# Four places in the hand-written order of ScalarE's and VectorE's work: low parts of a context tile, one weight rounding, two ternary quarters

## The chip, the cores and the metric

One Trainium2 chip; the same program runs on all 8 cores, each on two of the 16 sequences, with no exchange between them. The metric is device time in microseconds of the slowest core, median of the runs shown.

## The reference

One layer over `x` (16 x 64 x 512), with a context `ctx` of 16 x 1601 x 512:

```python
x = x + xattn(layernorm(x), ctx, ctx, mask)     # 16 heads of 32, 64 queries on 1601 keys
x = x + attn(layernorm(x))                      # self-attention, reshaped heads, rotary gain
x = x + ffn(layernorm(x))                       # bitlinear
def _weight_quant(w):
    scale = 1.0 / clip(mean(abs(w)), 1e-05)
    return clip(round(w * scale), -1.0, 1.0) / scale
def _bitlinear(x, w): return einsum('bsi,oi->bso', _act_quant(x), _weight_quant(w))
def ffn(x): return _bitlinear(silu(_bitlinear(x, w_gate)) * _bitlinear(x, w_up), w_down)
```

What matters here: keys and values are projections of the whole context (1601 rows for each of two sequences), softmax runs over 1601 keys, and the weights of the feed-forward layer are made ternary on the chip, which needs their mean first. Each of `w_gate`, `w_up`, `w_down` is handled in four quarters of 128 x 2048.

## The kernel before

The engines each run their own list of instructions, with semaphores written by hand. The cross-attention is done in four phases `(b, s)`: sequence `b`, half `s` of the heads. For each phase the table `PHASES` (L100) gives one sequence of steps, which PE (TensorE), ACT (ScalarE) and DVE (VectorE) walk through in that order, each doing only its own share of a step. An engine never goes past a step whose wait isn't met. Steps that matter:

- `fill n`: PE projects one piece of keys or values (twelve matmuls in three products of high and low parts, since each float32 operand is split into `_hi` and `_lo`) into one of three PSUM banks; ACT or DVE, by `ON_VECTOR`, empties it (`empty`, L651). Fill `n` waits until fill `n - 3` is emptied. A fill of keys for `c` tile `j` waits for that tile's high and low parts.
- `tile j`: ACT writes the two halves of the high part of a context tile (`act_tile`), DVE the two low parts (`dve_tile`, L817) from it.
- `scores n`: PE multiplies queries and a quarter of the keys for four heads; DVE adds the mask and takes the running minimum (`dve_cap`, L839), four instructions for a block. PE starts block `n` when all four of block `n - 1` are done.
- `exp i`: ACT takes the exponential of one head's row (L708), DVE inverts the sum and multiplies (`dve_normalise`, L843).
- `turn i`: PE transposes that row block in 13 pieces (`pe_turn`, L403), ACT copies the first eight chunks out of PSUM and DVE the rest (`lay`, L677) into `probT`. PE's turn `i` waits for row `i` normalised and for both copies of turn `i - 1`.
- `round n` and `ternary n`: quarter `n` of the first two weights. GpSimd (POOL) scales it in place (`pool_ternary`, L1122); then either ACT rounds it (`act_round`, L752) and DVE clamps it in one pass, or DVE does it all in two passes (`dve_ternary`, L970; L982 and L984). Quarters 5, 6 and 7 are of the second kind. They are wanted only by the feed-forward layer at the end.
- `key weights`, `value weights`: ACT writes the high parts of later projection weights into rooms that quarters 7 and 6 were read from, and waits for those to be rounded.
- `weigh`, `late`: PE multiplies `probT` with the values.

SP's queue issues the loads in one list. The raw quarters 3 to 7 share two rooms, `keys` (3, 5, 7) and `first` (4, 6): `load_raw(n)` (L1172) waits until the quarter before it in that room has been rounded, and behind it in the queue stand two biases and the projection weights `aw_k`, `aw_q`, later `aw_xo` and `aw_v`.

Of the kernel before, what the change touches and what calls it, by code (L numbers as in the profile page):

```python
# [64 lines left out]
for _b in range(B):  # L65
    for _half in range(2):
# [35 lines left out]
             ("scores", 2), ("value low", 0), ("fill", 12), ("gate sum", 3), ("scores", 3), ("exp", 0), ("fill", 13), ("exp", 1),  # L102
             ("fill", 14), ("turn", 0), ("exp", 2), ("fill", 15), ("turn", 1), ("exp", 3), ("fill", 16), ("turn", 2),
             ("fill", 17), ("turn", 3), ("fill", 18)],
    (0, 1): [("total", 0), ("scores", 0), ("fill", 19), ("scores", 1), ("fill", 20), ("fill", 21), ("tile", 0),
             ("scores", 2), ("fill", 22), ("scores", 3), ("exp", 0), ("fill", 23), ("exp", 1), ("fill", 24), ("turn", 0),
             ("exp", 2), ("weigh", (0, 7)), ("tile", 1), ("fill", 25), ("turn", 1), ("exp", 3), ("fill", 26), ("turn", 2),
             ("fill", 27), ("turn", 3), ("fill", 28), ("tile", 2), ("fill", 29), ("weigh", (7, CH)),
# [2 lines left out]
    (1, 0): [("scores", 0), ("fill", 34), ("up sum", 0), ("fill", 35), ("scores", 1), ("up sum", 1), ("mean", 0), ("fill", 36),  # L111
             ("up sum", 2), ("scores", 2), ("fill", 37), ("fill", 38), ("scores", 3), ("exp", 0), ("fill", 39), ("exp", 1),
             ("up sum", 3), ("fill", 40), ("turn", 0), ("exp", 2), ("fill", 41), ("round", 0), ("turn", 1), ("exp", 3),
             ("fill", 42), ("round", 1), ("turn", 2), ("ternary", 0), ("fill", 43), ("turn", 3), ("round", 2), ("ternary", 1),
             ("fill", 44)],
    (1, 1): [("scores", 0), ("total", 1), ("fill", 45), ("mean", 1), ("scores", 1), ("fill", 46), ("round", 3), ("scores", 2),
             ("fill", 47), ("scores", 3), ("exp", 0), ("fill", 48), ("exp", 1), ("round", 4), ("ternary", 2), ("fill", 49),
             ("turn", 0), ("exp", 2), ("ternary", 5), ("fill", 50), ("turn", 1), ("exp", 3), ("ternary", 6), ("fill", 51),
             ("turn", 2), ("ternary", 3), ("ternary", 4), ("fill", 52), ("turn", 3), ("root table", 0), ("ternary", 7),
             ("fill", 53), ("weigh", (0, 7)), ("key weights", 0), ("centre rows", 0), ("fill", 54), ("fill", 55),  # L120
             ("late", (0, 8)), ("centre", 0), ("fill", 56), ("value weights", 0), ("fill", 57), ("weigh", (7, 12)),
             ("late", (8, 12)), ("weigh", (LAST, CH)), ("outputs", 0), ("late", (LAST, CH)), ("outputs", 1)],
# [1333 lines left out]
```

How the kernel before makes its waits and increments, by code:

```python
        def split_products(pe, psum, pairs, ready=None, halves=range(2)):  # L339
            n = len(pairs) // 2
            for half in halves:
                if ready:
                    pe.wait_ge(c_hi_ready, ready + half)
                for i, (lh, ll, rh, rl) in enumerate(pairs[n * half:n * half + n]):
                    pe.matmul(psum, lh, rh, start=(half == 0 and i == 0), stop=False)
                    pe.matmul(psum, ll, rh, start=False, stop=False)
                if ready:
                    pe.wait_ge(c_lo_ready, ready + half)
                for i, (lh, ll, rh, rl) in enumerate(pairs[n * half:n * half + n]):
                    last = pe.matmul(psum, lh, rl, start=False, stop=(half == 1 and i == n - 1))
            return last
# [5 lines left out]
        def pe_fill(pe, n, halves=range(2)):  # L358
            kind, b, j, i = FILLS[n]
            if n >= FILL_BANKS:
                for e, count in emptied_through([n - FILL_BANKS]):
                    pe.wait_ge(emptied[e], count)
            if kind == "k":
                if n in (0, NK):
                    pe.wait_ge(wk_lo_ready, 3 if n else halves[0] + 1)
# [4 lines left out]
            else:  # L371
                if (b, i) == (0, 0):
                    pe.wait_ge(wv_lo_ready, 1)
                m, off = chunk_rows(i), (i - TILE_C0[j]) * P
# [6 lines left out]
        def pe_scores(pe, b, s, n):  # L381
            ph = 2 * b + s
            if n == 0 and ph == 0:
                pe.wait_ge(q_ready, 1)
                pe.wait_ge(pads_ready, 1)
            elif n == 0:
```

## Time and profile before

| | before |
|---|---|
| median of 3 runs | 280.66 us (280.05 to 281.73) |
| the profiled execution's time | 279.73 us |
| its span, slowest core (core 2) | 277.9 us |
| spans of the eight cores | 272.0 to 277.9 us |
| PE busy | 256.7 us (92%) |
| DVE, ACT, POOL busy | 163.8, 146.6, 49.3 us |
| phase (0,1) on core 2 | from about 71 us |
| phase (1,0) on core 2 | from about 128 us |
| phase (1,1) on core 2 | from about 163 us |

Rows of a timeline read: start, duration (us), engine, line, operation, output <- input, shapes, count; in brackets the idle time of the engine before it and what ended it. Rows of waits read: the waiting engine and line, who released it, idle time in all, times, the longest. Ends of PE's matmuls are modelled. Without a core named, a row is of core 2.

### The profile page before, as it was taken

To read this page: it belongs to the slowest core of one execution; us is meant where nothing else is said; L and a number is where in the kernel's file an instruction comes from. 1 tells how busy PE (TensorE), PEld (TensorE's weight loads), DVE (VectorE), ACT (ScalarE), POOL (GpSimd) and SP (SyncE) were. 2 spreads that over 40 slices of the span, in tenths; PEclk is the share of its full clock that TensorE was granted. 3 is DMA by queue.
4 is the path that set the end of the run, shared out by engine and by line. 5 is a ranking of instruction groups with operands and counts; after the bars stand their busy time and mean duration, and the time that the engine had idled before them with its cause. 6 is when DMAs were issued, how large, how long until landed. Compare 5 with 4: busy or idle time off the path is not lost.

```text
span 277.9 us, 5724 instructions; the slowest of 8 cores (272.0 to 277.9 us)
## 1 busy us (share of the span) xinstructions
PE 256.7 (92%) x2417; PEld 195.8 (70%) x2417; DVE 163.8 (59%) x357; ACT 146.6 (53%) x185; POOL 49.3 (18%) x44
## 2 busy tenths in 40 slices
PE   6599999999999999999999899997899899399986
PEld 2488876798676887987778776686687688275335
DVE  0366657854348572525674556669933478379592
ACT  2477385894124573602759953585430638532831
POOL 1000210000000000000023202324251490690010
PEclk9799999999999999999999999999999999959999
DMA  6999983002003040308994033647908497420001
GB/s 158 302 322 221 363 264 144 0 0 57 21 15 138 2 151 2 97 2 328 283 298 145 8 98 94 265 151 256 276 2 303 112 297 277 110 120 0 2 0 38
DMA packets 12985, 39.77 MB, mean 143 GB/s; under 512 B 3744, under 2 KB 6048, under 8 KB 9504
## 3 DMA queue, kind: packets, MB, share of 16 engines
q1 hardware_dynamic: 12416, 38.88, 43.9%
q10 hardware_dynamic: 544, 0.52, 0.8%
q8 instruction: 19, 0.31, 0.5%
q14 instruction: 6, 0.05, 0.1%
HBM read 38.88 MB, written 0.52 MB: 142 GB/s over the span
## 4 chain that ended last, share of the span: by engine, by line
PE 56%; DVE 13%; DMA 11%; ACT 8%; SPq 6%; issue 4%; DVEq 0%; ACTq 0%
PE PS L346 12%; PE PS L347 11%; PE PS L351 11%; PE PS L414 5%; DMA mask_raw<-in_mask 5%; PE PS L399 5%; DMA aw_v<-in_aw_v 4%; PE PS L438 3%; PE PS L495 3%; ACT prob L708 3%; SPq L1136 2%; DVE kT L984 2%; PE PS L587 2%; DMA v<-v_scratch 1%; ACT probT L682 1%
## 5 line engine op out<-in xcount | busy, mean ns | idle before, releaser
L346 PE MATMUL PS<-c_hi,wk_hi 128*128 128x512 f32 (+2 forms) x128 | 45.8, 364 | 4.6 <-DVE wk_lo L815 2.6
L347 PE MATMUL PS<-c_hi,wk_lo 128*128 128x512 f32 (+2 forms) x128 | 43.7, 348 | 0.0
L346 PE MATMUL PS<-wv_hi,c_hi 128*128 128x512 f32 (+1 forms) x104 | 43.0, 414 | 0.0
L347 PE MATMUL PS<-wv_hi,c_lo 128*128 128x512 f32 (+1 forms) x104 | 41.2, 396 | 0.0
L351 PE MATMUL PS<-c_lo,wk_hi 128*128 128x512 f32 (+2 forms) x128 | 34.1, 348 | 0.0
L839 DVE CUSTOM_DVE_ANT_0 prob<-PS,nmask,nmax 128x402 f32<-128x402 f32 x48 | 27.7, 633 | 10.4 <-PE PS L399 10.2
L346 PEld LDWEIGHTS PS<-c_hi,wk_hi 128*128 128x128 f32 x128 | 24.6, 192 | 12.4 <-issue 4.2
L351 PE MATMUL PS<-wv_lo,c_hi 128*128 128x512 f32 (+1 forms) x104 | 32.6, 395 | 0.0
L635 ACT ACTIVATE v_sb<-PS 128x512 f32<-128x512 f32 (+1 forms) x20 | 11.9, 597 | 37.4 <-PE PS L351 37.3
L414 PE MATMUL PS<-ident,prob 128*128 128x128 f32 (+1 forms) x208 | 25.4, 273 | 4.0 <-DVE probT L687 2.7
L708 ACT ACTIVATE prob<-prob,nmax 128x1608 f32<-128x1608 f32 x16 | 26.2, 1637 | 3.4 <-DVE nmax L839 3.4
L414 PEld LDWEIGHTS PS<-ident,prob 128*128 128x128 f32 (+1 forms) x208 | 22.9, 139 | 6.8 <-issue 5.1
L1127 POOL TENSOR_SCALAR up_in<-up_in,wscale 128x2048 f32<-128x2048 f32 x3 | 6.5, 2182 | 113.1 <-DMA up_in<-in_w_gate 113.1
L347 PEld LDWEIGHTS PS<-c_hi,wk_lo 128*128 128x128 f32 x128 | 24.8, 193 | 2.3
L346 PEld LDWEIGHTS PS<-wv_hi,c_hi 128*128 128x128 f32 (+1 forms) x104 | 19.1, 184 | 9.3 <-ACT v_sb L635 3.1
L351 PEld LDWEIGHTS PS<-c_lo,wk_hi 128*128 128x128 f32 x128 | 22.8, 193 | 2.8
L682 ACT ACTIVATE probT<-PS 128x1024 f32<-128x1024 f32 x16 | 16.5, 1029 | 14.7 <-PE PS L414 14.6
L351 PEld LDWEIGHTS PS<-wv_lo,c_hi 128*128 128x128 f32 (+1 forms) x104 | 19.1, 184 | 5.1
L663 ACT ACTIVATE kT<-PS,bk_col 128x512 f32<-128x512 f32 (+2 forms) x24 | 13.8, 582 | 16.3 <-PE PS L351 16.3
L347 PEld LDWEIGHTS PS<-wv_hi,c_lo 128*128 128x128 f32 (+1 forms) x104 | 19.2, 184 | 4.2
L815 DVE TENSOR_TENSOR c_lo<-c_raw,c_hi 128x1024 fp32r<-128x1024 f32 (+2 forms) x16 | 15.5, 990 | 9.1 <-ACT c_hi L693 8.9
L469 PE MATMUL PS<-ones 128*128 128x512 bf16 x65 | 18.0, 424 | 1.0 <-POOL ones L1234 1.0
(197 smaller groups left out, 391.8 us busy)
## 6 DMA issues: line engine op xcount, KB each, us to landing
c_raw<-in_ctx SPq DMA_DIRECT2D x8, 512.0 KB, 7.8
gate_in<-in_w_gate SPq DMA_DIRECT2D x4, 1024.0 KB, 18.6
up_in<-in_w_up SPq DMA_DIRECT2D x4, 1024.0 KB, 7.5
down_in<-in_w_down SPq DMA_DIRECT2D x4, 1024.0 KB, 12.3
up_in<-in_w_gate SPq DMA_DIRECT2D x3, 1024.0 KB, 7.4
raw_first<-in_w_up SPq DMA_DIRECT2D x2, 1024.0 KB, 4.8
raw_keys<-in_w_up SPq DMA_DIRECT2D x2, 1024.0 KB, 6.2
c_raw<-in_ctx SPq DMA_DIRECT2D x4, 322.0 KB, 8.7
```

Source lines behind the costliest of these rows:

```text
L346: pe.matmul(psum, lh, rh, start=(half == 0 and i == 0), stop=False)
L347: pe.matmul(psum, ll, rh, start=False, stop=False)
L351: last = pe.matmul(psum, lh, rl, start=False, stop=(half == 1 and i == n - 1))
L399: mm = pe.matmul(PS[S * h:S * h + S, i, 0:SW], qT[rows, HG * s + h, b, :], kT[rows, HG * s + h, n * SW:(n + 1) * SW], start=True, stop=True)
L414: mm = pe.transpose(PS[0:keys.stop - keys.start, c // 4, c % 4 * P:(c % 4 + 1) * P], prob[s][i][:, keys], ident[:, :])
L469: pe.matmul(PS[:, bank, :].rearrange("p (a n) -> p a n", a=2), halves[:, 0:P], halves.unsqueeze(1).to_broadcast([P, 2, 2 * P]), start=True ...
L635: return eng.activation(dst, src, ACT.Copy)
L663: ins = eng.activation(dst, src, ACT.Identity, bias=bk_col[:, i:i + 1])
L682: ins = eng.activation(dst[:, 0:8, :].rearrange("p c n -> p (c n)"), PS[:, 0:2, :].rearrange("p j n -> p (j n)"), ACT.Copy)
L708: act.activation(prob[s][i][:, 0:S2W], prob[s][i][:, 0:S2W], ACT.Exp, scale=-1.0, bias=nmax[:, i, SB - 1:SB], accum_out=rsum[:, i:i + 1]). ...
L815: dve.tensor_tensor(lo, raw, hi.bitcast(F32), ALU.subtract).then_inc(ready, 1)
L839: dve.tensor_tensor_reduce(prob[s][i][:, keys], PS[:, i, 0:SW], nmask[:, keys], 1.0, nmax[:, i, n - 1:n] if n else BIG, ALU.add, ALU.min, ...
```

## The change

The table `PHASES` is edited at four places; nothing else changes. In phase (0,1) the step `tile 0` comes ahead of `fill 21` (emptied by DVE). In phase (1,0) `turn 2` comes ahead of `round 1`. In phase (1,1) `ternary 5` comes ahead of `exp 2`, and `ternary 6` moves from behind `exp 3` to behind `turn 3`, just ahead of `ternary 7`. PE has no share in a tile, a rounding or a ternary step, so the order of its own instructions is the same.

```diff
     (0, 1): [("total", 0), ("scores", 0), ("fill", 19), ("scores", 1), ("fill", 20),
-             ("fill", 21), ("tile", 0),
+             ("tile", 0), ("fill", 21),
              ("scores", 2), ("fill", 22), ("scores", 3),
...
     (1, 0):
...
-             ("fill", 42), ("round", 1), ("turn", 2), ("ternary", 0), ("fill", 43), ("turn", 3), ("round", 2), ("ternary", 1),
+             ("fill", 42), ("turn", 2), ("round", 1), ("ternary", 0), ("fill", 43), ("turn", 3), ("round", 2), ("ternary", 1),
...
     (1, 1):
...
-             ("turn", 0), ("exp", 2), ("ternary", 5), ("fill", 50), ("turn", 1), ("exp", 3), ("ternary", 6), ("fill", 51),
-             ("turn", 2), ("ternary", 3), ("ternary", 4), ("fill", 52), ("turn", 3), ("root table", 0), ("ternary", 7),
+             ("turn", 0), ("ternary", 5), ("exp", 2), ("fill", 50), ("turn", 1), ("exp", 3), ("fill", 51), ("turn", 2),
+             ("ternary", 3), ("ternary", 4), ("fill", 52), ("turn", 3), ("ternary", 6), ("root table", 0), ("ternary", 7),
```

## Rows read from the trace of the kernel before

**Rows 1.** The page, busy time and share of the span by engine
```profile
PE 256.7 (92%) x2417; PEld 195.8 (70%) x2417; DVE 163.8 (59%) x357; ACT 146.6 (53%) x185; POOL 49.3 (18%) x44
```

**Rows 2.** Span and mean granted clock of two cores
```profile
core 2: 277.9 us, clock 0.981
core 3: 274.9 us, clock 0.975
```

**Rows 3.** PE's waits: two of core 2, then one of core 3
```profile
PE PS L414 <- DVE probT L687: 2.7, 2, 1.6
...
PE PS L438 <- ACT v_sb L635: 0.5, 1, 0.5
...
PE PS L414 <- DVE probT L687: 0.2, 1, 0.2
```

**Rows 4.** Timeline, phase (0,1), around fill 21 and the third score block
```profile
79.40 1.14 ACT L693 ACTIVATE c_hi<-c_raw 128x512 fp32r<-128x512 f32 x2
...
81.70 0.69 DVE L636 COPY v_sb<-PS 128x512 f32<-128x512 f32 x1 [3.51 <-PE PS L351]
82.31 1.28 DVE L815 TENSOR_TENSOR c_lo<-c_raw,c_hi 128x512 fp32r<-128x512 f32 x2
...
83.52 0.63 DVE L839 CUSTOM_DVE_ANT_0 prob<-PS,nmask,nmax 128x402 f32<-128x402 f32 x1
...
85.97 0.94 PE L399 MATMUL PS<-kT,qT 32*64 32x402 f32 x16 [0.44 <-DVE nmax L839]
```

**Rows 5.** Timeline, phase (1,0), around turns 2 and 3
```profile
157.25 1.94 ACT L758 ACTIVATE kT<-up_in 128x2048 bf16<-128x2048 f32 x1
...
158.62 0.28 DVE L687 COPY probT<-PS 65x128 f32<-65x128 f32 x1
...
159.06 1.05 ACT L682 ACTIVATE probT<-PS 128x1024 f32<-128x1024 f32 x1
...
160.20 1.61 PE L414 MATMUL PS<-ident,prob 128*128 128x128 f32 x13 [1.36 <-ACT probT L682]
```

**Rows 6.** Timeline, phase (1,1), turns 0 to 3 on core 2
```profile
180.24 1.99 POOL L1127 TENSOR_SCALAR raw_keys<-raw_keys,wscale 128x2048 f32<-128x2048 f32 x1 [1.96 <-DMA raw_keys<-in_w_up]
...
184.20 0.27 DVE L687 COPY probT<-PS 65x128 f32<-65x128 f32 x1
...
186.23 0.16 DVE L846 RECIPROCAL rinv<-rsum 128x1 f32<-128x1 f32 x1 [1.76 <-ACT prob L708]
...
187.40 1.22 DVE L982 TENSOR_SCALAR kT<-raw_keys 128x2048 bf16<-128x2048 f32 x1
...
188.19 2.29 POOL L1127 TENSOR_SCALAR raw_first<-raw_first,wscale 128x2048 f32<-128x2048 f32 x1 [5.97 <-DMA raw_first<-in_w_up]
...
188.53 1.63 ACT L708 ACTIVATE prob<-prob,nmax 128x1608 f32<-128x1608 f32 x1
...
188.66 2.38 DVE L984 TENSOR_SCALAR kT<-kT 128x2048 bf16<-128x2048 bf16 x1
...
191.97 1.61 PE L414 MATMUL PS<-ident,prob 128*128 128x128 f32 x13 [1.60 <-DVE probT L687]
...
197.46 1.61 PE L414 MATMUL PS<-ident,prob 128*128 128x128 f32 x13 [1.08 <-DVE probT L687]
```

**Rows 7.** Timeline of DVE and POOL on core 3, same phase
```profile
180.17 2.49 DVE L848 TENSOR_SCALAR prob<-prob,rinv 128x1608 f32<-128x1608 f32 x1
...
190.05 0.69 DVE L984 TENSOR_SCALAR kT<-kT 128x2048 bf16<-128x2048 bf16 x1
...
182.28 2.24 POOL L1127 TENSOR_SCALAR raw_keys<-raw_keys,wscale 128x2048 f32<-128x2048 f32 x1 [0.46 <-DMA raw_keys<-in_w_up]
```

**Rows 8.** Loads: issuing queue, count, KB each, median us from issue to landing
```profile
gate_in<-in_w_gate SPq DMA_DIRECT2D x4, 1024.0 KB, 18.6
...
raw_keys<-in_w_up SPq DMA_DIRECT2D x2, 1024.0 KB, 6.2
...
aw_v<-in_aw_v SPq DMA_DIRECT2D x1, 1024.0 KB, 10.2
```

More of the change, by code:

```diff
@@ L104 @@
              ("fill", 17), ("turn", 3), ("fill", 18)],
-    (0, 1): [("total", 0), ("scores", 0), ("fill", 19), ("scores", 1), ("fill", 20), ("fill", 21), ("tile", 0),
+    (0, 1): [("total", 0), ("scores", 0), ("fill", 19), ("scores", 1), ("fill", 20), ("tile", 0), ("fill", 21),
              ("scores", 2), ("fill", 22), ("scores", 3), ("exp", 0), ("fill", 23), ("exp", 1), ("fill", 24), ("turn", 0),
```

## The prediction

> **What bounds the kernel now.** I read the cores first: the slowest, core 2, spans 277.9 us, core 3 only 274.9 [rows 2]. The profiled execution took 279.73 us, so 1.83 us lie around the span; the median of the runs, 280.66, is 0.93 above it. Then the shares: TensorE (PE) is busy 92% of the span [rows 1] and heads the chain of waits, so over most of the kernel a microsecond is won only where PE stands still. So next PE's own waits on core 2 [rows 3]. What lies where the change works: 2.7 us in two pieces until VectorE (DVE) has copied turned rows into `probT`, two more, 1.36 and 0.44, stand in the timelines of the next two groups. Core 3 has only 0.2 us of the first kind [rows 3], which is most of why it ends 3 us sooner. The timelines of the engines around these waits tell who is late and behind what.
>
> **Place 1, low parts ahead of fill 21 (phase 0,1).** DVE stood idle 3.51 us, until PE had finished fill 21 at 81.70, emptied it (0.69), did the two low parts (1.28 together), and only at 83.52 began the four caps of the score block; PE, which wants all four before the next block, started it at 85.97, 0.44 late [rows 4]. The low parts' input was there earlier: ACT's two high parts ran from 79.40 for 1.14, so to 80.54 [rows 4]. In the new order DVE does the first low part as the first half is ready (79.97) and the second until about 80.54 + 0.64 = 81.2, inside the idle time, then empties fill 21 at 81.70 as before and caps from 81.70 + 0.69, say 82.4. First cap to PE's start took 85.97 - 83.52 = 2.45, so the caps allow PE at 84.85; PE is itself free at 85.97 - 0.44 = 85.53. Gain **0.44**, with 0.7 to spare. The added wait: DVE now waits for ACT's high parts ahead of emptying fill 21, and fill 24, three fills on, waits for that bank. Fill 24 comes two score blocks later on PE, so this costs nothing unless the high parts are late by several us, and then the caps would be late in either order. TensorE does nothing for the low parts here, ACT's and SP's orders don't change.
>
> **Place 2, ACT's copy ahead of rounding 1 (phase 1,0).** ACT rounds a weight quarter for 1.94 us from 157.25 and only at 159.06 copies its part of turn 2 (1.05, to 160.11); PE starts turn 3 at 160.20 after 1.36 idle [rows 5]. PE's turn 2 was done when the rounding began, so in the new order ACT's copy runs from about 157.3 to 158.3. Who is late then is DVE, whose part of the same copy ends at 158.62 + 0.28 = 158.90 [rows 5]; with the 0.1 that passed between ACT's end and PE's start, PE goes at 159.0. Gain **1.20** of the 1.36. The rounding ends at 160.1 instead of 159.2. Behind it stands ACT's emptying of fill 43 (one bank, wanted by fill 46 some 8 us on), then ACT's copy of turn 3, which can't start until PE's turn 3 is through at 159.0 + 1.6 = 160.6, when both are done: covered. If that cover went, the cost is at most the 1.9 of a rounding on the next scores. DVE's second clamp needs rounding 1, and comes after turn 3 on DVE: covered.
>
> **Places 3 and 4, two ternary quarters on DVE (phase 1,1).** A quarter is two passes. On core 2 the first took 1.22 from 187.40, the second 2.38 from 188.66, to 191.04; on core 3 the same second pass took 0.69 [rows 6, 7]. On core 2 GpSimd (POOL) scaled the next quarter from 188.19 to 190.48 [rows 6], and the pass ended 0.56 after that: it had stood until POOL let go. Only then did DVE copy turn 1, and PE's turn 2 started at 191.97, 1.60 late; the second quarter did the same to turn 3, at 197.46, 1.08 late [rows 6].
> Quarter 5 now goes ahead of exp 2. Its input is scaled by POOL at 180.24 + 1.99 = 182.23 [rows 6], so from DVE's end of turn 0 (184.20 + 0.27) it runs at once: 1.22 + 0.69, to 186.4, and POOL begins its next piece only at 188.19. DVE was idle there for 1.76, waiting for ACT's exp 2, until 186.23 [rows 6]; so exp 2's normalising starts 0.2 later (186.4, some 1.25 long: 187.7), the copy of turn 1 follows (0.9, to 188.6), and PE, free at 191.97 - 1.60 = 190.37, finds it done with 1.8 to spare. Gain **1.60**. Queued behind the moved quarter on DVE are exp 2's normalising and that copy; on PE, turn 2. If POOL's input came late, PE would lose only what exceeds these 1.8.
> Quarter 6 goes behind turn 3. DVE then normalises exp 3 as ACT ends it (188.53 + 1.63 = 190.16 [rows 6], so about 190.4 to 191.7) and copies turn 2 by 192.6; PE's fill 52 ends near 190.4 + 1.4 + 2.9 = 194.7. Gain **1.08**. Later, quarters 6 and 7 stand in a row after turn 3, 4 x about 1 us = 3.8, ending near 200.6 with everything else 2.7 earlier. ACT's key weights wait for quarter 7's first pass (199.9), by when ACT has its table load and fill 53 behind it; queued behind them on ACT is the emptying of fill 56, three fills and two blocks of weighing on. Cost 0, a possible 0.5 off the path.
> SP's queue: the load for quarter 7 goes out when quarter 5's first pass is done, so at 185.7 instead of 187.40 + 1.22 = 188.6 [rows 6], and two biases and two projection weights behind it also some 2.9 earlier. Such a load landed 6.2 after issue (median of two [rows 8]), so POOL scales quarter 7 near 192 instead of 193.6. Then it stands beside the two clamps after turn 2, which can slip to about 195.4; turn 3's copy isn't wanted before PE is through with turn 3 (196.1). Bounds of this: 0 and, below, 0.9.
>
> **The sum.** 0.44 + 1.20 + 1.60 + 1.08 = 4.3 on core 2. Ends of PE's matmuls are modelled, and an unheld one starts up to 0.15 before the end of its forerunner; with three such places the upper bound is 4.8. From PE's turns on, every load is released by something in PE's own course, so it all shifts together: 277.9 - 4.3 = 273.6. Core 3, on which the waits of places 1 and 2 stand as well, gains 0.44 + 1.20 + 0.2 = 1.8: 274.9 - 1.8 = 273.1 [rows 2, 3]. So the slowest core stays at **273.6**, 275.4 with what lies around; from the median 280.66 the same 4.3 leads to **276.4**.
>
> **Rivals.** *The other cores set the end.* Core 3 comes out only 0.5 below core 2, and who collides with POOL depends on landings that vary by core. In a run in which the slowest core is one without collisions, the gain is its 1.8: 278.8. For it: core 3's row of 0.2. Against: in the profiled execution the slowest is one with both collisions.
> *The collision moves.* With quarter 7's load 2.9 earlier, POOL can run two pieces back to back near 189.5 to 193.5, and exp 3's normalising could wait for both: to about 194.4, copy of turn 2 to 195.3, PE's turn 3 held 0.6 to 0.9: 277.2. Against it: on core 3 two POOL pieces lay 0.46 apart (up to 182.28), a normalising of 2.49 from 180.17 ended at 182.66, so it got in between [rows 7], and a wait for one piece is covered. The Trainium skill, "SBUF — State Buffer", section "Who interferes with whom", says that whoever of VectorE (in a two-port mode) and GpSimd issues first holds the shared ports for the whole instruction and the other is fully blocked; by that rule moving work past a POOL piece is a gain only if no new piece meets a DVE pass on the path, which is this rival. Rows 6 and 7 agree with the rule (2.38 beside POOL, 0.69 without).
> *Given back at the weights, or slower.* `aw_v` landed 10.2 after issue on core 2 [rows 8], and PE then lost 0.5 to the copy queued on ACT behind its rounding [rows 3]. Every microsecond more in landing is one on PE. Now the cores differ in when they ask; if the change brings them level and the landing grows to 14.5, all 4.3 is gone (280.7); beyond it the kernel is slower: at 18.6, the longest median landing of a 1 MB load on the page, 8.4 - 4.3 = 4.1 over, 284.8. Against: the loads' order and amount are the same, and cores already overlap there.
>
> **How the numbers follow.** Forecast (gain 3.2 to 5.2): 0.68. Other cores set the end (1.4 to 3.2): 0.16. Collision moves (277.2): 0.07. Given back to within 0.5%: 0.06; slower: 0.03. Half a per cent, 1.4 us, is about what a measurement of this kernel can tell from no change. Faster by over 0.5%: the first three, less a little, 0.89; within: 0.08; slower: 0.03. The range runs from 275.2 (4.8 gained, and 0.7 for what the tail's clock and landings vary) to 278.8 (the second case).
>
> **What would show it.** After: the wait at the third score block of phase (0,1) gone; PE's wait on ACT's `probT` replaced by at most 0.2 on DVE's; no wait on DVE's `probT` on any core, and second passes of 0.69 in quarters 5 to 7; cores held like core 2 gaining 4 or more, those like core 3 about 2. Wrong it is if a new `probT` wait stands at turn 2 or 3, if ACT's wait for `aw_k` reaches PE, or if `aw_v`'s landing grows.

## The result, and the profile after

The changed kernel takes 276.42 us (median; 276.37 to 276.73), beside 281.2 for the kernel before in the same comparison: ratio 0.9838, 95% interval 0.9801 to 0.9874. The profiled execution took 276.4 us. A second comparison gave 276.34 beside 280.23, ratio 0.9873 (0.985 to 0.9896). The predicted time was 276.4. Executions in which a die ran at a lower clock, or that took over 1.5% longer than the fastest of their kernel, are in none of the comparisons here; of one kernel below, the one with both quarters moved, only three are left by that, without one of 282.74 us in which core 0 alone was late.

The page's busy times after, then the spans of core 0, now the slowest, and of core 2, the slowest of before [rows 1, 2]:

```profile
PE 257.3 (94%) x2417; PEld 197.5 (72%) x2417; DVE 158.3 (58%) x357; ACT 146.2 (53%) x185; POOL 47.4 (17%) x44
```
```profile
core 0: 274.6 us, clock 0.971
core 2: 269.0 us, clock 0.987
```

On core 2 DVE's busy time fell from 163.8 to 159.7 us, and in the mean of the cores from 162.7 to 160.4, though it does the same 357 instructions: a pass that stands while POOL works counts as busy. PE's waits after, core 0 (the first and the third answer to [rows 3]; of the second, core 2 had 0.7 in two pieces before, and the one of 0.44 is gone):

```profile
PE PS L438 <- ACT v_sb L635: 0.6, 1, 0.6
PE PS L399 <- DVE nmax L839: 0.3, 1, 0.3
PE PS L414 <- DVE probT L687: 0.2, 1, 0.2
```

The 2.7 us of `probT` that core 2 had are gone there too. What is left is 0.16 to 0.20 on each of the eight cores. Place 1 after, timeline of core 0 [rows 4]:

```profile
80.15 1.15 ACT L693 ACTIVATE c_hi<-c_raw 128x512 fp32r<-128x512 f32 x2
80.81 1.30 DVE L815 TENSOR_TENSOR c_lo<-c_raw,c_hi 128x512 fp32r<-128x512 f32 x2 [1.86 <-ACT c_hi L693]
...
82.45 0.69 DVE L636 COPY v_sb<-PS 128x512 f32<-128x512 f32 x1 [0.35 <-PE PS L351]
83.29 0.64 DVE L839 CUSTOM_DVE_ANT_0 prob<-PS,nmask,nmax 128x402 f32<-128x402 f32 x1
...
86.21 0.93 PE L399 MATMUL PS<-kT,qT 32*64 32x402 f32 x16
```

The low parts end at 82.11, inside what was idle time; the first cap follows the emptied bank, and PE's next block has no wait in its row. By the table this block is `scores 3`, the fourth of the phase; the prediction and an expectation below call it the third. Place 2 [rows 5]:

```profile
157.50 1.05 ACT L682 ACTIVATE probT<-PS 128x1024 f32<-128x1024 f32 x1
158.26 0.68 DVE L686 COPY probT<-PS 128x512 f32<-128x512 f32 x1
158.40 1.94 ACT L758 ACTIVATE kT<-up_in 128x2048 bf16<-128x2048 f32 x1
158.86 0.28 DVE L687 COPY probT<-PS 65x128 f32<-65x128 f32 x1
...
159.28 1.61 PE L414 MATMUL PS<-ident,prob 128*128 128x128 f32 x13 [0.20 <-DVE probT L687]
160.93 1.03 ACT L682 ACTIVATE probT<-PS 128x1024 f32<-128x1024 f32 x1 [0.16 <-PE PS L414]
```

ACT's copy now goes ahead of the rounding (their rows overlap by 0.15, as they did in the old order), DVE's last piece is now the late one by 0.20, and ACT's copy of turn 3 waits for PE and not for the rounding, which ended at 160.34. Places 3 and 4 [rows 6]:

```profile
184.25 1.23 DVE L982 TENSOR_SCALAR kT<-raw_keys 128x2048 bf16<-128x2048 f32 x1 [0.89 <-POOL raw_keys L1127]
...
185.51 0.69 DVE L984 TENSOR_SCALAR kT<-kT 128x2048 bf16<-128x2048 bf16 x1
...
188.16 2.00 POOL L1127 TENSOR_SCALAR raw_first<-raw_first,wscale 128x2048 f32<-128x2048 f32 x1 [3.95 <-DMA raw_first<-in_w_up]
...
189.29 1.58 PE L414 MATMUL PS<-ident,prob 128*128 128x128 f32 x13
...
189.56 1.45 DVE L848 TENSOR_SCALAR prob<-prob,rinv 128x1608 f32<-128x1608 f32 x1
...
193.51 1.58 PE L414 MATMUL PS<-ident,prob 128*128 128x128 f32 x13
...
195.94 1.21 DVE L982 TENSOR_SCALAR kT<-raw_first 128x2048 bf16<-128x2048 f32 x1
...
199.05 1.92 ACT L693 ACTIVATE aw_k_hi<-aw_k 128x2048 fp32r<-128x2048 f32 x1 [0.51 <-DVE kT L982]
```

Turns 2 and 3 (189.29 and 193.51) follow their forerunners after 4.22 us each, where it was 5.98 and 5.49 on core 2. What meets POOL's piece now is exp 3's normalising, held 0.39 here (1.45 instead of 1.06) and 1.35 on core 3, covered on both. Quarter 5 even waits 0.89 for its input on this core, covered too. The second passes of quarters 5 to 7 take 0.69 to 0.70 on all eight cores.

**One measure for all runs.** The times scatter by about 1 us between executions, the traces much less. From the timeline of each core I take the start of the first score block of phase (0,1) (the first row of L399) and of the first weighing of phase (1,1) (the first row of L438), and call the distance the way; on core 0 after it is 197.83 - 71.84 = 125.99. All four places lie on it. Before, it has three levels, by which turns of (1,1) waited for VectorE; after, one:

```
us from the first scores of (0,1) to the first weighing of (1,1); cores in brackets
                       turn 3, 0.2     turn 2, 1.6   turns 2 and 3, 1.6 and 1.1
before                 128.1-128.2 (3) 129.5 (2)     130.7 (3)
all four edits         126.0 (8)
all four, again        126.0 (8)
```

So the cores gained 2.2, 3.5 or 4.7 us by what they had lost, 3.5 in the mean. After, no turn of (1,1) waits. The mean span of the eight cores fell by the same 3.5 us (275.2 to 271.7), for what lies around the way stayed as it was in the mean: 70.9 and 71.0 us ahead of it, 74.9 and 74.8 behind it.

### The profile page after: what moved, and what is told of

It reads as the page before. It is cut to its first block, busy times and chain, and to the rows that moved or that the text cites. A ratio compares the mean times of both kernels' runs of the same rounds, so it can differ in the third digit from the quotient of the medians.

```text
span 274.6 us, 5724 instructions; the slowest of 8 cores (269.0 to 274.6 us)
## 1 busy us (share of the span) xinstructions
PE 257.3 (94%) x2417; PEld 197.5 (72%) x2417; DVE 158.3 (58%) x357; ACT 146.2 (53%) x185; POOL 47.4 (17%) x44
## 4 chain that ended last, share of the span: by engine, by line
PE 77%; DMA 11%; ACT 5%; DVE 4%; issue 2%; SPq 1%; ACTq 0%; DVEq 0%
PE PS L346 16%; PE PS L347 15%; PE PS L351 15%; PE PS L414 7%; PE PS L399 5%; DMA c_raw<-in_ctx 4%; DMA aw_v<-in_aw_v 4%; PE PS L438 3%; PE PS L495 3%; PE PS L484 3%; PE PS L469 3%; DMA v<-v_scratch 2%; ACT prob L708 2%; PE PS L587 2%; PE PS L457 2%
## 5 line engine op out<-in xcount | busy, mean ns | idle before, releaser
L347 PE MATMUL PS<-c_hi,wk_lo 128*128 128x512 f32 (+2 forms) x128 | 44.3, 352 | 0.0
L682 ACT ACTIVATE probT<-PS 128x1024 f32<-128x1024 f32 x16 | 16.5, 1030 | 10.5 <-PE PS L414 10.3
L815 DVE TENSOR_TENSOR c_lo<-c_raw,c_hi 128x1024 fp32r<-128x1024 f32 (+2 forms) x16 | 15.4, 990 | 10.1 <-ACT c_hi L693 9.9
```

The costliest lines, as they stand in the source:

```text
L347: pe.matmul(psum, ll, rh, start=False, stop=False)
L682: ins = eng.activation(dst[:, 0:8, :].rearrange("p c n -> p (c n)"), PS[:, 0:2, :].rearrange("p j n -> p (j n)"), ACT.Copy)
L815: dve.tensor_tensor(lo, raw, hi.bitcast(F32), ALU.subtract).then_inc(ready, 1)
```

## The experiments

**Each edit alone.** First place 1:

```diff
-             ("fill", 20), ("fill", 21), ("tile", 0),
+             ("fill", 20), ("tile", 0), ("fill", 21),
```

> Place 1 alone (the step of tile 0 ahead of fill 21). My theory (each wait of PE is a term of its own): the start of the third score block of phase (0,1) comes 3.86 us after that of the second, as with all four edits, instead of 4.37; so PE's way from the first score block of (0,1) to the first weighing of (1,1) is 0.5 shorter on every core (127.6 to 130.2 instead of 128.1 to 130.7), the two copy waits of phase (1,1) stay where they stand before (up to 1.6 and 1.1 us), and the time falls by about 0.5 us, which the comparison of times can hardly tell from none. Rival (the wait is given back behind fill 21, whose bank is emptied later): fill 24 or the fourth score block waits for it and the way is as long as before.

Measured: ratio 0.9985 (0.9962 to 1.0008). The start of `scores 3` moved from 4.37 to 3.86 us behind that of `scores 2` on every core, and the way fell by 0.5 at each level: 127.6 (3 cores), 129.0 (3), 130.2 (2). In the traces the gain is there and nothing is given back at fill 24; the times can't tell it from none.

Place 2:

```diff
-             ("fill", 42), ("round", 1), ("turn", 2), ("ternary", 0),
+             ("fill", 42), ("turn", 2), ("round", 1), ("ternary", 0),
```

> Place 2 alone (turn 2 ahead of rounding 1). My theory: turn 3 of phase (1,0) starts 3.54 us after turn 2 instead of 4.70, with 0.2 left for VectorE's part of the copy; PE's way from the first score block of (0,1) to the first weighing of (1,1) is 1.2 shorter on every core, and the time falls by about 1.2 us to a ratio of 0.996. Rival (ScalarE's rounding only moves and holds a later copy or fill): a wait on ScalarE of up to 1.9 us stands at turn 3's copy, fill 46 or the first scores of (1,1), and the way is as long as before.

Measured: ratio 0.9958 (0.9935 to 0.998). Turn 3 came 3.55 us after turn 2 on most cores (3.65 at most) instead of 4.7, and the way was 127.0 (3 cores), 128.3 (3), 129.5 (2), so 1.2 less at each level. No wait on ACT took its place.

The two quarters, each alone:

```diff
-             ("turn", 0), ("exp", 2), ("ternary", 5), ("fill", 50),
+             ("turn", 0), ("ternary", 5), ("exp", 2), ("fill", 50),
```

> Quarter 5 alone ahead of exp 2. My theory: on the cores where GpSimd's next piece met quarter 5's second pass, the wait of 1.6 us at turn 2 of phase (1,1) goes; quarter 6 still stands ahead of turn 2's copy and the load of quarter 7, which waits for quarter 5's first pass, lands some 3 us earlier, so GpSimd's piece for quarter 7 can meet quarter 6's second pass: the wait at turn 3 stays at about 1.1 where it was and may come up to 1.1 to 1.6 on cores that had none. The slowest core gains 0 to 1.6 us, ratio 0.994 to 1.000. Rival (the wait is that of two passes in front of a copy, whatever GpSimd does): turn 2's wait goes on all cores alike and turn 3's stays as it was on each core.

```diff
-             ("turn", 1), ("exp", 3), ("ternary", 6), ("fill", 51),
+             ("turn", 1), ("exp", 3), ("fill", 51),
...
-             ("turn", 3), ("root table", 0),
+             ("turn", 3), ("ternary", 6), ("root table", 0),
```

> Quarter 6 alone behind turn 3. My theory: the wait of about 1.1 us at turn 3 of phase (1,1) goes on the cores that had it, the wait of 1.6 at turn 2 stays where GpSimd's piece meets quarter 5's second pass, because quarter 5 stands where it stood. The slowest core gains about 1.1 us, ratio 0.996; a core that had no wait gains nothing. Rival (other cores set the end): PE's way gets shorter on the cores with the wait, and the time of the slowest core stays within 0.3 us.

Measured: ratios 0.9987 (0.9942 to 1.0031) and 0.9959 (0.9914 to 1.0005), so neither time is clear of no change; the traces tell more. With quarter 6 moved alone, five cores had 127.8 and three 129.45, on which only turn 2 waited. That wait on core 1 of that kernel:

```profile
188.74 2.05 POOL L1127 TENSOR_SCALAR raw_first<-raw_first,wscale 128x2048 f32<-128x2048 f32 x1 [5.67 <-DMA raw_first<-in_w_up]
188.96 2.38 DVE L984 TENSOR_SCALAR kT<-kT 128x2048 bf16<-128x2048 bf16 x1
...
192.27 1.61 PE L414 MATMUL PS<-ident,prob 128*128 128x128 f32 x13 [1.60 <-DVE probT L687]
```

With quarter 5 moved alone turn 2 waited on no core, but turn 3 on seven of eight, by 0.3 to 2.6 us, more than I had expected. The worst, core 2:

```profile
193.27 1.99 POOL L1127 TENSOR_SCALAR raw_first<-raw_first,wscale 128x2048 f32<-128x2048 f32 x1 [8.21 <-DMA raw_first<-in_w_up]
...
193.83 2.29 DVE L848 TENSOR_SCALAR prob<-prob,rinv 128x1608 f32<-128x1608 f32 x1
...
196.04 1.21 DVE L982 TENSOR_SCALAR kT<-raw_first 128x2048 bf16<-128x2048 f32 x1
196.70 2.38 POOL L1127 TENSOR_SCALAR raw_keys<-raw_keys,wscale 128x2048 f32<-128x2048 f32 x1 [1.43 <-DMA raw_keys<-in_w_up]
...
197.28 2.35 DVE L984 TENSOR_SCALAR kT<-kT 128x2048 bf16<-128x2048 bf16 x1
...
200.56 1.61 PE L414 MATMUL PS<-ident,prob 128*128 128x128 f32 x13 [2.62 <-DVE probT L687]
```

Two of DVE's steps met a piece of POOL here, one after the other: the normalising (2.29 where it takes 1.06 alone) and quarter 6's second pass (2.35 where it takes 0.69). The earlier load of quarter 7 brought the second one about. The ways lie between 127.7 and 130.5. This is the prediction's rival "the collision moves", and it happened, in the kernel that has only half of the pair.

**Both quarters together**, places 1 and 2 as before (the diffs above, both):

> Both quarters moved (5 ahead of exp 2, 6 behind turn 3), places 1 and 2 as before. My theory (the two moves need each other: each alone leaves the other quarter ahead of a copy that PE waits for): no wait at turns 2 and 3 of phase (1,1) on any core, and PE's way from the first score block of (0,1) to the first weighing of (1,1) is the same on all cores, 127.7 us (125.98 with all four, and 0.51 and 1.16 for the places left out); the time falls by 2.5 to 3.0 us, ratio 0.989 to 0.991, twice the sum of the two moves alone (0.9987 and 0.9959). Rival (gains add up as measured alone): ratio 0.995.

Measured: the way is 127.62 to 127.69 on all cores, no `probT` wait from DVE on any. The time didn't follow as expected: 280.61 and 279.11, beside a mean of 281.4, so 0.9946. So the same kernel again, for its time:

> Both quarters moved, once more, for its time: the first comparison rested on two undisturbed runs, 279.11 and 280.61, so 0.9946 of the mean of the four of before beside them. Theory of the slowest core (the core that ends last is mostly one that collided twice, and wins 3.0 us): ratio 0.989 to 0.991. Rival (what counts is near the mean over the cores, whose way gets 129.45 - 127.66 = 1.8 us shorter, since start and tail decide as often who ends last): ratio 0.992 to 0.996.

One execution: 278.53, beside a mean of 280.75 of the eight of before, 0.992. Three executions are few; their ratios, 0.9946 and 0.992, lie in the rival's 0.992 to 0.996 and not in the 0.989 to 0.991 of the slowest core's theory. The profiled execution of 280.61 ended on core 7, which took 79.6 us from the first weighing to the end, at a mean granted clock of 0.90 there, beside 73.9 to 75.8 us and 0.95 to 0.98 on cores 0 to 5; so that time holds more than the order of the steps. How much the pair alone brings stays open; that the way has one level with it is shown.

**Is it POOL?** The order of before, with two short pieces of POOL (it leaves 2016 of the 2048 columns of quarters 6 and 7 unscaled):

```diff
-            pool.tensor_scalar(raw, raw, wscale[:, i:i + 1], MAGIC, ALU.mult, ALU.add).then_inc(w_scaled, 1)
+            some = raw[:, 0:32] if TERNARY.index((i, q)) in (6, 7) else raw
+            pool.tensor_scalar(some, some, wscale[:, i:i + 1], MAGIC, ALU.mult, ALU.add).then_inc(w_scaled, 1)
```

> The order of before, but GpSimd scales only 32 of the 2048 columns of quarters 6 and 7 (the rest of these two quarters stays unscaled, so their values are not the reference's). My theory (quarter 5's and 6's second passes stand until GpSimd lets go): GpSimd's two pieces are short, both second passes take 0.69 us on every core, the waits at turns 2 and 3 of phase (1,1) are at most 0.1 and 0.4, and PE's way from the first score block of (0,1) to the first weighing of (1,1) is 128.1 us on all cores, without any move. Rival (two passes of VectorE ahead of a copy are late by themselves, or wait for their input): waits of 1.6 and 1.1 us stay on two to six cores and the ways lie between 128.1 and 130.7.

Core 1, around turn 2:

```profile
190.19 0.76 POOL L1128 TENSOR_SCALAR raw_first<-raw_first,wscale 128x32 f32<-128x32 f32 x1 [6.31 <-DMA raw_first<-in_w_up]
...
190.82 0.69 DVE L984 TENSOR_SCALAR kT<-kT 128x2048 bf16<-128x2048 bf16 x1
...
192.46 1.61 PE L414 MATMUL PS<-ident,prob 128*128 128x128 f32 x13
```

The way is 127.76 to 127.82 on all eight cores, the second passes take 0.69 to 0.70, and no turn of (1,1) waits for DVE, with both quarters where they stood. So the two passes are not too long for their place; what made them late was POOL beside them. The way even lies below the 128.1 expected. The reason is in the rows of before: on the three cores of the lowest level exp 3's normalising had met POOL too (1.57 to 1.67, here 1.06), which was their 0.2 at turn 3. Its single time, 280.32, is still that of before (280.26 to 282.44 beside it): the span that sets it, 278.5 on core 4, is that of a core with 2.5 and 2.1 us of waits in the last part of the kernel, for the probabilities and for the quantised rows, and with a mean granted clock of 0.93 from its first weighing to its end.

**How much cover is left?** All four edits, POOL's work on quarters 6 and 7 doubled:

```diff
+            if TERNARY.index((i, q)) in (6, 7):
+                pool.tensor_scalar(raw, raw, 1.0, 0.0, ALU.mult, ALU.add).then_inc(w_passed, 1)
+                pool.wait_ge(w_passed, TERNARY.index((i, q)) - 5)
             pool.tensor_scalar(raw, raw, wscale[:, i:i + 1], MAGIC, ALU.mult, ALU.add).then_inc(w_scaled, 1)
```

> All four edits, and GpSimd goes twice over quarters 6 and 7 (a pass times 1 ahead of the scaling), so some 4.3 us of GpSimd in a row instead of 2.0 to 2.3, once near exp 3's normalising and once near the two clamps and turn 3. My theory (1.8 us of cover at each turn, and VectorE waits for one piece at a time): the waits at the turns of phase (1,1) stay within 0.3 us on every core, and PE's way from the first score block of (0,1) to the first weighing of (1,1) stays at 126.0 to 126.3 us. Rival (the collision only moves, and VectorE doesn't get in between two pieces in a row): on most cores a wait of 0.6 to 0.9 us or more at turn 3, and a way of 126.6 us and more.

Core 0, POOL's two times two pieces and what DVE did meanwhile:

```profile
186.23 1.93 POOL L1128 TENSOR_SCALAR raw_first<-raw_first 128x2048 f32<-128x2048 f32 x1 [6.64 <-DMA raw_first<-in_w_up]
...
188.25 1.99 POOL L1130 TENSOR_SCALAR raw_first<-raw_first,wscale 128x2048 f32<-128x2048 f32 x1
188.36 2.73 DVE L848 TENSOR_SCALAR prob<-prob,rinv 128x1608 f32<-128x1608 f32 x1
190.22 2.64 POOL L1128 TENSOR_SCALAR raw_keys<-raw_keys 128x2048 f32<-128x2048 f32 x1
191.01 0.67 DVE L686 COPY probT<-PS 128x512 f32<-128x512 f32 x1
...
192.30 1.58 PE L414 MATMUL PS<-ident,prob 128*128 128x128 f32 x13
192.95 2.83 POOL L1130 TENSOR_SCALAR raw_keys<-raw_keys,wscale 128x2048 f32<-128x2048 f32 x1
193.92 0.69 DVE L686 COPY probT<-PS 128x512 f32<-128x512 f32 x1
```

The way is 125.98 to 126.00 on all cores and the time 276.51: nothing of POOL's two extra passes (1.93 and 2.64) reaches PE. The normalising waits for one piece, gets in between that and the next, and the next piece is held in its turn (2.64).

**The same lock later, and a faster kernel.** On core 5 of the changed kernel POOL scales the down weights while DVE rounds two of their quarters, ahead of the last residual sum:

```profile
236.99 8.78 POOL L1127 TENSOR_SCALAR down_in<-down_in,wscale 128x2048 f32<-128x2048 f32 x4 [1.58 <-DVE wscale L964]
...
241.60 2.34 DVE L982 TENSOR_SCALAR tern_down<-down_in 128x2048 bf16<-128x2048 f32 x1
...
243.97 2.34 DVE L984 TENSOR_SCALAR tern_down<-tern_down 128x2048 bf16<-128x2048 bf16 x1
...
253.55 0.49 PE L578 MATMUL PS<-ident_b,hq 128*128 128x128 bf16 x4 [1.57 <-DVE hq L1081]
```

Both passes are held, and PE waits 1.57 for the quantised rows. Four of the eight cores have such a wait of 1.6 to 2.2. So the second of these quarters was moved too, and beside it the changed kernel was timed again:

> The changed kernel itself once more, beside the next two on one chip. My theory (its stretch is free of collisions on every core): PE's way from the first score block of (0,1) to the first weighing of (1,1) is 125.98 on all cores again, ratio 0.982 to 0.988. Rival (the first comparison was a lucky one, since the mean over cores of the stretch fell only 3.5 us and not 4.3): ratio 0.988 to 0.991.

```diff
-            for q in range(2):
-                dve_ternary(dve, 2, q)
+            dve_ternary(dve, 2, 0)
             dve.wait_ge(o_added, 1)
...
             copy_half(dve, "dve", hq_turned, hqT_half, hqT_ready)
-            for q in range(2, QUARTERS):
+            for q in range(1, QUARTERS):
```

> All four edits, and the second quarter of the down weights on VectorE moved the same way: from ahead of the last residual sum to behind the copy of the turned activations. My theory (GpSimd's four pieces for the down weights hold VectorE's two quarters ahead of that sum, and PE waits 1.6 to 2.2 us for the quantised rows on four of the eight cores): that wait is at most 0.5 on every core, and the slowest core gains 0.3 to 1.5 us on the changed kernel, ratio to it 0.995 to 0.999. Rival (PE's filler matmuls ahead of that wait, or the sum itself, end at the same time anyway): the wait goes but the distance from the product of probabilities and values to the first gate product is as long as before, and the time is that of the changed kernel.

And one more step on top of that:

```diff
-              ("fill", 56), ("value weights", 0), ("fill", 57),
+              ("fill", 56), ("fill", 57), ("value weights", 0),
...
+            pe_project_split(pe, 6, "v", qkv_done["v2p"])
             for bank, cols in zip(Q_BANKS, D_HALVES):
                 pe_project_split(pe, bank, "q", qkv_done["q2p"], cols)
-            pe_project_split(pe, 6, "v", qkv_done["v2p"])
```

(DVE's bias of the values goes ahead of that of the queries in the same way.)

> On top of the last one: PE projects the values of the self-attention ahead of the queries (VectorE's bias of them likewise), and the last filled values are emptied ahead of the value weights' high parts on ScalarE. My theory (PE waits 2.6 to 4.2 us for the values to come back through memory, a way that starts with their projection, the last of three): the values start back 4 us earlier, the scores 1.2 us later, PE reaches the product of probabilities and values 1.5 to 2.5 us earlier and its 0.6 us wait for the emptied values is gone; ratio to the changed kernel 0.988 to 0.994. Rival (the probabilities become the last to arrive): the wait for them takes the place of the wait for the values, and at most 1 us is gained.

Measured, beside 280.23 of before: all four edits again 276.34, ratio 0.9873 (0.985 to 0.9896, so with its upper end in the range that the rival gave); the down quarter later 275.94, 0.9853 (0.9828 to 0.9878); values first 274.47, 0.9792 (0.9762 to 0.9822). The down quarter alone is 0.9986 of the changed kernel by medians, and the two intervals overlap, so its gain isn't established by the times. By the traces the wait for the rows is 0.3 at most (it had been 0.5 to 2.2 on the eight cores), and from the start of the last attention projection (L484) to the first gate product (L587) it takes 10.1 us in the mean of the cores instead of 11.4. The last kernel, 0.9932 of the changed one (within the 0.988 to 0.994 expected, but with the down quarter's part in it) and 0.9947 of the one it was built on, is the fastest of the study. But PE began the product of probabilities and values 16.4 us after the projections in the mean of the cores, where it was 16.9 in the changed kernel and 17.2 with the down quarter alone: 0.5 to 0.8 sooner, not the 1.5 to 2.5 expected. On cores 4, 5 and 7 the wait for the values is 0.2 or less and the product came after 14.8 to 15.0; on the other five it came after 16.4 to 18.4. Core 0:

```profile
227.41 0.33 SPq L1217 DMA_DIRECT2D v_scratch<-v_row  x1
...
230.88 1.91 ACT L749 ACTIVATE tern_down<-down_in 128x2048 bf16<-128x2048 f32 x1 [1.38 <-DMA down_in<-in_w_down]
...
232.19 2.67 SPq L1222 DMA_DIRECT2D v<-v_scratch  x4
...
239.12 1.61 PE L559 MATMUL PS<-v,pT 64*64 64x33 f32 x64 [3.57 <-DMA v<-v_scratch]
```

The values now leave while a load of the down weights is still on its way (it lands at 230.88), and SP can issue the way back only 4.8 us after the way out; from issue to landing that write took 4.8 us on this core and 2.0 on core 5, where the last down weights landed 0.1 us after the write was issued. On the other seven cores the write landed 1.3 us after the last load of down weights, 2.9 to 5.5 us after its own issue. So on most cores what the order gave went to the load beside it. That is read from the rows; no run moved that load.

## Why the prediction was right, and where not

- **Place 1**, 0.44: measured 0.51 on every core, ahead of the fourth score block; as forecast, low parts inside the idle time, nothing late behind fill 21. The difference is the start of a matmul that lies a little before its forerunner's modelled end.
- **Place 2**, 1.20 of 1.36, with DVE's copy next late: measured 1.16, and the 0.20 of wait stands on DVE's `probT`, as the profile was to show. The rounding behind it cost nothing.
- **Places 3 and 4**, 1.60 and 1.08: 1.76 and 1.27 on a core with both waits. The reason, POOL beside the second passes, holds: with POOL's pieces cut the wait is gone in the old order. The 0.16 and 0.19 more are the modelled ends that made the upper bound of 4.8: the way of core 2 fell by 130.70 - 125.93 = 4.77, not 4.3.
- **Cores without collisions** were to gain 1.8 and gained 2.2. The term 0.2 was too small: it counted only PE's wait, while turns 2 and 3 came 4.30 and 4.66 us behind their forerunners on core 3 and come 4.22 behind them now, which is 0.5.
- **Cover.** Quarter 5 was to run at once; on core 0 it waited 0.89 for POOL, on the other seven not. Exp 3's normalising did meet POOL (1.45 above, up to 2.41), the key weights did wait 0.51 on ACT, and neither reached PE. Quarter 7's load was issued at 185.50 (forecast 185.7), but scaled at 193.32, not near 192: the landing took longer than the 6.2 of before. It was covered all the same.
- **Where it failed: "so the slowest core stays".** Core 2 came out at 269.0, not 273.6, and core 0 is last with 274.6. Of core 2's 8.9 us, 4.8 are the way; it also began phase (0,1) 2.4 us earlier than before, ahead of all four edits, and took 1.7 less from the first weighing to the end, where `aw_v` landed in 6.8 us instead of 10.2. Core 0 took 76.8 us from the first weighing to its end where the other seven took 74.2 to 75.0. Its row of waits has one part of the reason: `aw_v` landed late, PE lost 0.6, and then 2.1 and 4.2 in the waits for the probabilities and the values. The granted clock is the other part. PE waited 8.6 us in all in this stretch on core 0 and as long on core 1, but core 1 took only 74.2. Here is the stretch on core 0, then on core 1:

```profile
197.83:274.60 76.77, 65.53 (x836) 46.38 (x835) 44.89 (x99) 32.92 (x43) 26.71 (x20) 0.95 0.41 124
```
```profile
197.70:271.90 74.20, 63.01 (x836) 44.28 (x835) 46.68 (x99) 32.92 (x43) 27.67 (x20) 1.00 0.39 122
```

  The first busy time is PE's: the same 836 matmuls took 2.5 us longer on core 0. The granted clock (third number from the end) was 1.00 throughout on core 1; on core 0 it fell, in the 4.2 us of idle time, to 0.50, the lower of its two levels, and was back at 1.00 by 248. Cores 2, 6 and 7 had the same mean of 0.95 in their ends, but only 5.5 to 6.3 us of waits. In the profile of before it was core 2 that had the longest such end, 76.1 us, beside both collisions. Who is last is decided by start, way and end together, and which cores collide differs with the execution. So the 4.3 was the right sum for a way, on a core with both waits and even a little short, but not a reason for the time of the slowest core: that gained 4.8 us by the medians of the first comparison and 3.9 by those of the second, beside a mean gain of the way of 3.5 and 4.7 on the worst cores. That 276.4 met 276.42 so closely is in part luck: for the profiled execution the same sum gave 275.4, and that took 276.4. The rival "the other cores set the end" holds in part; its price of 278.8 was too high, since it took the slowest core for one with no collision at all.
- **The other rivals.** The collision did move in the kernel with quarter 5 alone (up to 2.6 us), and didn't reach PE with quarter 6 moved as well, not even with POOL's pieces doubled. The copies that PE waits for are not held by POOL themselves: one took its 0.69 in the middle of a POOL piece (193.92 beside 192.95 to 195.78), where the normalising took 2.73, and all 142 such copies of 128x512 out of PSUM beside a POOL piece in the profiles of this study took 0.67 to 0.69, as they do alone. They are held only by what stands ahead of them on DVE. The Trainium skill, "SBUF — State Buffer", section "Who interferes with whom", says that a VectorE instruction with at most one input in SBUF and outside the two-port modes doesn't contend with GpSimd; the rows agree. A landing of `aw_v` that eats the gain didn't come: over the eight cores it took 7.1 to 10.3 us before and 6.8 to 10.3 after. But it moved between the cores: on core 2 it fell from 10.2 [rows 8] to 6.8, and PE's 0.5 went; on core 0, which became the last, it rose from 8.3 to 10.3, and the 0.6 came. That much of this rival did happen.

## What to carry to other kernels

Where an in-place pass of VectorE takes three times as long on some cores as on others, look at what GpSimd does in that stretch; work that is wanted late can go to a place where nothing queued behind it is wanted soon, and of the two such works beside each other here both had to move, since the first move brought the data of the next one earlier. Measure such a change between two instructions of the bottleneck engine on every core: that distance repeated to 0.1 us within a level here, while the time of the slowest core, which also has its start and its end in it, scatters by 1. And a gain read from one core's waits is the gain of that core; for the time, ask which of start, middle and end makes a core the last one.

## What the runs showed that was not expected

- GpSimd and VectorE took turns: with two GpSimd pieces in a row (188.25 and 190.22) the waiting normalising ran between them and ended 0.85 us after the first, and the second piece took 2.64 instead of 1.99. So in these rows VectorE waited for one piece, 2 us, and not for the whole series.
- The collisions fall out differently in each profile of kernels with the old order there (before: cores 1, 2 and 6 with both; with place 1 alone: 4 and 7; with place 2 alone: 3 and 4), but the ways fall on the same three levels each time, less what that place gained.
- In the fastest kernel the 16 matmuls of the last attention projection took 3.78 us on core 0 and 6.26 on core 1. The granted clock there, core 1 and then core 0:

```profile
241.00:246.00 5.00, 5.00 (x14) 4.03 (x13) 3.16 (x3) 2.55 (x3) 4.14 (x2) 0.54 0.00 0
```
```profile
242.70:246.50 3.80, 3.80 (x19) 3.26 (x18) 3.45 (x4) 3.46 (x5) 2.18 (x1) 0.96 0.00 0
```

  The columns are the stretch, its length, busy time of PE, its weight loads, DVE, ACT and POOL, and then the granted clock: 0.54, near the lower of its two levels (1.2 GHz of 2.4), against 0.96. On both cores it fell behind the wait for the values, of 1.57 us on core 1 and 3.57 on core 0. On core 0 it was back at 1.00 by 243, on core 1 only between 245 and 246; why it lasted longer there is not shown. Part of what the shorter wait gave on core 1 went there again.
